# A decoder layer in one kernel: side jobs moved between fill banks, a store issued one pair later, FFN splits 20 slots sooner, one norm on GpSimd

## The edit

- `PE_EXTRA` and its partners on the other engines: most side jobs that stood at "mid" of a slot with `n % 4 == 0` move to "end" of a slot with `n % 4 == 1`; context jobs spread over slots 0 to 13; the routing jobs stand one to three slots sooner; `combine` from slot 60 to 58, adjacency 3 from 58 to 57.
- Top-k steps run from slot 3 to 54 instead of 5 to 57.
- The second split of x^T for tokens of the second half moves from slots 13 and 15 to 17 and 21.
- Six FFN splits move from slots 36, 40, ..., 56 to 16, 20, ..., 36, and their loads with them.
- The store of `combine`, with the `cw` loads behind it, stands behind the weight loads of `q == 14` instead of those of `q == 13`.
- GpSimd makes `v`'s `lo` part of pair 0 before the context parts, and `normalise(0)` before the second context part.
- Norm 1 of batches 0 and 1 goes from ScalarE (slots 39, 40) to GpSimd (slots 38, 39), with no `shift` for them.
- At the end ScalarE takes the roots of batches 0 and 1 before the last `h_hi`, and VectorE their reciprocals before the last `h_lo`; `silu(0)` and `hidden(2, 0)` are issued a step sooner.

```diff
-SPLIT_SLOT = {36 + 4 * i: i for i in range(EARLY)}
+SPLIT_SLOT = {16 + 4 * i: i for i in range(EARLY)}
@@
 PE_EXTRA = {
-    (0, "mid"): [("proj", 0)], (1, "end"): [("proj", 1)], (2, "mid"): [("proj", 2)], (3, "end"): [("proj", 3)],
-    (4, "mid"): [("sims", 0)], (6, "mid"): [("sims", 1)], (8, "mid"): [("sims", 2)], (10, "mid"): [("sims", 3)],
-    (30, "mid"): [("adjacency", 0)], (32, "mid"): [("adjacency", 1)], (46, "mid"): [("turn", 0)], (48, "mid"): [("turn", 1)],
-    (50, "mid"): [("route", 0)], (52, "mid"): [("logits", 0)], (54, "mid"): [("onehot", 0)], (56, "mid"): [("cand", 0)],
-    (42, "mid"): [("adjacency", 2)], (58, "mid"): [("adjacency", 3)], (60, "mid"): [("combine", 0)]}
+    (0, "mid"): [("proj", 0)], (1, "end"): [("proj", 1)], (2, "mid"): [("sims", 0)], (5, "end"): [("proj", 2)], (6, "mid"): [("sims", 1)],
+    (9, "end"): [("proj", 3)], (10, "mid"): [("sims", 2)], (13, "end"): [("sims", 3)],
+    (30, "mid"): [("adjacency", 0)], (34, "mid"): [("adjacency", 1)], (42, "mid"): [("adjacency", 2)],
+    (45, "end"): [("turn", 0)], (46, "mid"): [("turn", 1)], (49, "end"): [("route", 0)], (50, "mid"): [("logits", 0)],
+    (53, "end"): [("onehot", 0)], (54, "mid"): [("cand", 0)], (57, "end"): [("adjacency", 3)], (58, "mid"): [("combine", 0)]}
@@
-TOPK_OF_SLOT = {n: 3 + n % 2 for n in range(5, 35)}
-TOPK_OF_SLOT.update({n: 2 + n % 2 for n in range(36, 58)})
+TOPK_OF_SLOT = {n: 3 + n % 2 for n in range(3, 35)}
+TOPK_OF_SLOT.update({n: 2 + n % 2 if n > 35 else 1 for n in range(35, 55)})
@@ ACT_EXTRA (the other tables follow PE_EXTRA)
-    (13, "end"): [("xt_hi", 1, 0)], (15, "end"): [("xt_hi", 1, 1)],
-    (38, "mid"): [("root", 0, 0)], (39, "mid"): [("norm", 0, 0)], (40, "mid"): [("norm", 0, 1)],
+    (17, "end"): [("xt_hi", 1, 0)], (21, "end"): [("xt_hi", 1, 1)],
+    (38, "mid"): [("root", 0, 0)], (43, "mid"): [("root", 1, 0)], (44, "mid"): [("norm", 1, 0)],
@@ DVE_AFTER
-             45: [("last_stats", 0)], 46: [("last_stats", 1)]}
+             45: [("last_stats", 0)], 46: [("last_stats", 1)], 47: [("last_inverse", 0), ("last_inverse", 1)]}
@@ POOL_EXTRA
-              (54, "end"): [("mask", 0), ("exp", 0)], (57, "end"): [("kept", 0)]}
+              (38, "end"): [("norm", 0)], (39, "end"): [("norm", 1)], (52, "end"): [("mask", 0), ("exp", 0)], (55, "end"): [("kept", 0)]}
@@ SyncE, in the loop over q
-                i = q - 9 + RAW_BUFS
+                i = q - 4 + RAW_BUFS
                 if RAW_BUFS <= i < EARLY:
                     load_wf(i)
-                if q == 13:
+                if q == 14:
                     store_combine(0)
                     for n in range(CW_BUFS):
                         load_cw(n)
@@ GpSimd
+            def norm_first(b):
+                pool.wait_ge(rstd_done[0], 1)
+                for t in (2 * b, 2 * b + 1):
+                    ins = pool.tensor_scalar(xs[:, t, :], xs[:, t, :], mv[:, t, 0:1], rstd[:, t:t + 1], ALU.subtract, ALU.mult)
+                ins.then_inc(normed_pool, 1)
@@
             piece_lo("a", 0)
             piece_lo("b", 0)
+            piece_lo("v", 0)
             pool.wait_ge(wctx_hi_done, 1)
@@
                 if c == 0:
-                    piece_lo("v", 0)
                     piece_lo("a", 1)
+                    normalise(0)
@@ ScalarE, the end
-            hidden_hi(NBLOCKS - 1)
...
-            for b in range(BATCH):
-                last_root(b)
+            last_root(0)
+            last_root(1)
+            hidden_hi(NBLOCKS - 1)
+            last_root(2)
+            last_root(3)
             last_norm(2)
@@ TensorE, behind the slots
             turn_probs(ITEMS - 1)
+            hidden(2, 0)
             project_out(ITEMS // 2 - 2)
             weigh_values(ITEMS - 2)
-            hidden(2, 0)
```

More of the change, by code:

```diff
@@ L81 @@
 A_JOBS = [job for n in range(NBLOCKS) for at in ("gate", "up", "down") for job in PE_BLOCK.get((n, at), [])]
-TOPK_OF_SLOT = {n: 3 + n % 2 for n in range(5, 35)}
-TOPK_OF_SLOT.update({n: 2 + n % 2 for n in range(36, 58)})
+TOPK_OF_SLOT = {n: 3 + n % 2 for n in range(3, 35)}
+TOPK_OF_SLOT.update({n: 2 + n % 2 if n > 35 else 1 for n in range(35, 55)})
 ACT_EXTRA = {
-    (0, "mid"): [("proj_hi", 0)], (1, "end"): [("proj_hi", 1)], (2, "mid"): [("proj_hi", 2)], (3, "end"): [("proj_hi", 3)],
-    (4, "mid"): [("sims", 0)], (6, "mid"): [("sims", 1)], (8, "mid"): [("sims", 2)], (10, "mid"): [("sims", 3)],
-    (5, "end"): [("tanh", 0)], (7, "end"): [("tanh", 1)], (9, "end"): [("tanh", 2)], (11, "end"): [("tanh", 3)],
-    (13, "end"): [("xt_hi", 1, 0)], (15, "end"): [("xt_hi", 1, 1)],
-    (38, "mid"): [("root", 0, 0)], (39, "mid"): [("norm", 0, 0)], (40, "mid"): [("norm", 0, 1)],
-    (43, "mid"): [("root", 1, 0)], (44, "mid"): [("norm", 1, 0)],
-    (46, "mid"): [("turned_hi", 0)], (48, "mid"): [("turned_hi", 1)], (50, "end"): [("logits_t", 0)],
-    (52, "mid"): [("logits", 0)], (54, "mid"): [("exp", 0), ("onehot", 0)], (56, "mid"): [("cand", 0)], (60, "mid"): [("combine", 0)]}
+    (0, "mid"): [("proj_hi", 0)], (1, "end"): [("proj_hi", 1)], (2, "mid"): [("sims", 0)], (5, "end"): [("proj_hi", 2)], (6, "mid"): [("sims", 1)],
+    (9, "end"): [("proj_hi", 3)], (10, "mid"): [("sims", 2)], (13, "end"): [("sims", 3)],
+    (4, "mid"): [("tanh", 0)], (8, "mid"): [("tanh", 1)], (12, "mid"): [("tanh", 2)], (14, "mid"): [("tanh", 3)],
+    (17, "end"): [("xt_hi", 1, 0)], (21, "end"): [("xt_hi", 1, 1)],
+    (38, "mid"): [("root", 0, 0)], (43, "mid"): [("root", 1, 0)], (44, "mid"): [("norm", 1, 0)],
+    (45, "end"): [("turned_hi", 0)], (46, "mid"): [("turned_hi", 1)], (49, "end"): [("logits_t", 0)],
+    (50, "mid"): [("logits", 0)], (52, "mid"): [("exp", 0)], (53, "end"): [("onehot", 0)], (54, "mid"): [("cand", 0)],
+    (58, "mid"): [("combine", 0)]}
 ACT_BEFORE = {4: [("norm", 0, 2), ("norm", 0, 3)], 5: [("norm", 1, 2)], 8: [("exp", 1)]}
@@ L99 @@
 DVE_EXTRA = {
-    (0, "mid"): [("proj_lo", 0)], (1, "end"): [("proj_lo", 1)], (2, "mid"): [("proj_lo", 2)], (3, "end"): [("proj_lo", 3)],
-    (13, "end"): [("xt_lo", 1, 0)], (15, "end"): [("xt_lo", 1, 1)],
-    (30, "mid"): [("symmetric", 0)], (32, "mid"): [("symmetric", 1)],
+    (0, "mid"): [("proj_lo", 0)], (1, "end"): [("proj_lo", 1)], (5, "end"): [("proj_lo", 2)], (9, "end"): [("proj_lo", 3)],
+    (17, "end"): [("xt_lo", 1, 0)], (21, "end"): [("xt_lo", 1, 1)],
+    (30, "mid"): [("symmetric", 0)], (34, "mid"): [("symmetric", 1)],
     (35, "start"): [("add", 0), ("add", 1)], (36, "end"): [("stats", 0, 0)], (37, "end"): [("stats", 0, 1), ("moments", 0, 0)],
[L104 to L108, removed]
+    (38, "end"): [("inverse", 0, 0)], (40, "end"): [("mix", 0)], (41, "end"): [("mix", 1), ("stats", 1, 0)],
+    (42, "mid"): [("symmetric", 2)], (42, "end"): [("stats", 1, 1), ("moments", 1, 0)],
+    (43, "end"): [("inverse", 1, 0), ("shift", 1, 0)], (44, "end"): [("norm", 0)],
+    (45, "end"): [("turned_lo", 0)], (46, "mid"): [("turned_lo", 1)], (50, "end"): [("top", 0)], (51, "end"): [("choose", 0), ("secondary", 0)],
+    (52, "end"): [("sums", 0)], (53, "end"): [("weights", 0)], (54, "end"): [("best", 0)], (55, "end"): [("take", 0, 0)],
+    (56, "end"): [("take", 0, 1)], (57, "end"): [("sum", 0), ("symmetric", 3)]}
 DVE_BEFORE = {4: [("mix", 2), ("mix", 3), ("stats", 1, 2), ("stats", 1, 3), ("moments", 1, 1)]}
@@ L113 @@
              8: [("sums", 1), ("weights", 1)], 9: [("best", 1)], 10: [("take", 1, 0)], 11: [("take", 1, 1)], 12: [("sum", 1)],
-             45: [("last_stats", 0)], 46: [("last_stats", 1)]}
-POOL_EXTRA = {(6, "end"): [("scale", 0)], (8, "end"): [("scale", 1)], (10, "end"): [("scale", 2)], (12, "end"): [("scale", 3)],
-              (54, "end"): [("mask", 0), ("exp", 0)], (57, "end"): [("kept", 0)]}
+             45: [("last_stats", 0)], 46: [("last_stats", 1)], 47: [("last_inverse", 0), ("last_inverse", 1)]}
+POOL_EXTRA = {(6, "end"): [("scale", 0)], (9, "end"): [("scale", 1)], (13, "end"): [("scale", 2)], (15, "end"): [("scale", 3)],
+              (38, "end"): [("norm", 0)], (39, "end"): [("norm", 1)], (52, "end"): [("mask", 0), ("exp", 0)], (55, "end"): [("kept", 0)]}
 POOL_AFTER = {7: [("mask", 1)], 8: [("exp", 1)], 9: [("kept", 1)]}
@@ L265, in program @@
         stats_done, mv_done, std_done, rstd_done, shift_done = sem_each("stats_done mv_done std_done rstd_done shift_done", 3)
-        normed, normed_act, normed_dve = sem_each("normed normed_act normed_dve")
+        normed, normed_pool, normed_act, normed_dve = sem_each("normed normed_pool normed_act normed_dve")
         x2_turned, x2t_hi_done, x2t_lo_done = sem_each("x2_turned x2t_hi_done x2t_lo_done")
@@ L523, in kept_weights @@
                 pool.tensor_tensor(kept[:], sec_w[:], moved[0][:], ALU.subtract).then_inc(kept_done, 1)
-            steps = {"scale": scale, "mask": secondary_mask, "exp": secondary_exp, "kept": kept_weights}
+            steps = {"scale": scale, "norm": norm_first, "mask": secondary_mask, "exp": secondary_exp, "kept": kept_weights}
             def run(found):
@@ L535, in _ @@
```

(23 more changed lines are left out.)

## The computation

```python
x = layernorm(x + attention(x, W_Q, W_K, W_V, W_O))       # 16 heads of 128, causal, softmax
# graph attention on the context; x is used as the adjacency that is mixed in
Q, K = ctx @ Wq.T, ctx @ Wk.T
sim = einsum('bhnd,bhmd->bnm', Q, K) / (sqrt(16) * 4)
mask = sim >= (76th largest of each row)                   # top_k with k = int(256 * 0.3)
A = sigmoid(sim) * mask;  A = (A + A.T) / 2
g = sigmoid(gamma_raw)
x = layernorm(x + (1 - g) * x + g * A)
# mixture of experts: 32 experts of width 96, all computed, weighted by `combine`
p = softmax(x @ gate.T); top-8; 4 primary, 4 secondary, a secondary expert may be
    rerouted to the most similar primary one; combine = weights per token and expert
y = sum over e of (silu(x @ Wg[e].T) * (x @ Wu[e].T)) @ Wd[e].T * combine[:, e]
x = layernorm(x + y)
```

## Baseline

| what | value |
|---|---|
| runs | 573.6, 573.04, 571.15 us; median 573.04 |
| profiled execution | 573.65 us, span 571.9 us, granted TensorE clock 0.975 |
| PE (matmul) busy | 530.5 us, 93% of the span |
| PEld (weight load) busy | 473.0 us, 83% |
| DVE busy | 372.7 us, 65% |
| ACT busy | 317.8 us, 56% |
| POOL busy | 319.5 us, 56% |
| DMA, share of 16 engines' span | 24.5% (hardware queue) |

### Its profile

One profiled execution on the slowest core, in us unless ns is written; L12 is line 12 of the kernel. 1 busy time (PEld: TensorE's weight loads), 2 busy tenths in 40 slices (PEclk: granted clock), 3 DMA queues, 4 the chain that ended last, 5 costly groups with the idle time before them and its releaser, 6 DMA issues.

```text
span 571.9 us, 10295 instructions
## 1 busy us (share of the span) xinstructions
PE 530.5 (93%) x3384; PEld 473.0 (83%) x3384; DVE 372.7 (65%) x988; ACT 317.8 (56%) x753; POOL 319.5 (56%) x348
## 2 busy tenths in 40 slices
PE   8789999999999999899978779989899999999993
PEld 6679899999999988898867668868688888888883
DVE  2346688888778769776888723868954454544565
ACT  5566767767776786976665435775322323323223
POOL 3755767656665757567665334476724565543324
PEclk9889999999999999899999889999899999999998
DMA  6630211122112221221110051244124423211102
GB/s 183 210 107 29 66 57 48 55 75 66 56 48 57 64 61 53 93 70 58 59 30 2 4 176 38 82 139 122 37 79 122 114 93 124 84 67 63 56 19 74
DMA packets 26294, 43.46 MB, mean 76 GB/s; under 512 B 3905, under 2 KB 10177, under 8 KB 26241
## 3 DMA queue, kind: packets, MB, share of 16 engines
q1 hardware_dynamic: 26240, 42.79, 24.5%
HBM read 41.60 MB, written 1.18 MB: 75 GB/s over the span
## 4 chain that ended last, share of the span: by engine, by line
PE 61%; DVE 14%; ACT 14%; issue 6%; DMA 2%; POOL 1%; SPq 1%; POOLq 0%; ACTq 0%; DVEq 0%
PE bank_f L1076 7%; PE bank_f L1078 7%; PE bank_f L1077 7%; PE bank_s L1076 5%; PE bank_s L1078 5%; PE bank_s L1077 5%; PE bank_a L1076 4%; PE bank_a L1078 4%; PE bank_a L1077 4%; ACT probs L624 3%; PE bank_z L1078 2%; PE bank_z L1077 2%; PE bank_z L1076 2%; PE bank_t L1208 2%; ACT qk_hi L593 2%
## 5 line engine op out<-in xcount | busy, mean ns | idle before, releaser
L495 POOL TENSOR_SCALAR probs_n<-probs,inv_sum,zero 128x128 f32<-128x128 f32 (+1 forms) x128 | 64.2, 512 | 104.8 <-DVE inv_sum L817 104.6
L567 POOL TENSOR_TENSOR silu_c<-silu_g,cw 128x512 f32<-128x512 f32 x48 | 63.2, 1317 | 99.6 <-ACT silu_g L742 64.4
L785 DVE TENSOR_TENSOR h_lo<-h_sb,h_hi 128x512 fp32r<-128x512 f32 x48 | 62.4, 1299 | 79.2 <-ACT h_hi L749 79.0
L624 ACT ACTIVATE probs<-s_neg,row_min 128x128 f32<-128x128 f32 (+1 forms) x128 | 57.2, 448 | 97.8 <-DVE row_min L811 97.7
L479 POOL TENSOR_TENSOR wf_lo<-wf_raw,wf_hi 128x768 fp32r<-128x768 f32 x24 | 49.6, 2067 | 3.2 <-ACT wf_hi L646 3.2
L785 DVE TENSOR_TENSOR qk_lo<-bank_f,qk_hi 128x512 fp32r<-128x512 f32 x64 | 44.2, 690 | 7.1 <-ACT qk_hi L593 7.1
L742 ACT ACTIVATE silu_g<-bank_s 128x512 f32<-128x512 f32 x24 | 14.4, 599 | 58.9 <-PE bank_s L1078 58.9
L1076 PE MATMUL bank_f<-wv_hi,xt_hi 128*128 128x256 f32 x128 | 39.5, 309 | 7.7 <-DVE qk_lo L785 4.3
L1076 PE MATMUL bank_a<-wo_hi,z_hi 128*128 128x256 f32 x128 | 39.2, 306 | 7.0 <-DVE z_lo L785 6.9
L479 POOL TENSOR_TENSOR v_lo<-v_raw,v_hi 128x512 fp32r<-128x512 f32 x32 | 41.4, 1293 | 4.7 <-ACT v_hi L605 4.7
L742 ACT ACTIVATE silu_g<-bank_f 128x512 f32<-128x512 f32 x24 | 14.4, 599 | 51.0 <-PE bank_f L1078 51.0
(11 more groups left out here) (238 smaller groups left out, 1910.5 us busy)
## 6 DMA issues: line engine op xcount, KB each, us to landing
wf_raw<-w_ffn SPq DMA_DIRECT2D x24, 384.0 KB, 3.8
cw<-combine_dram SPq DMA_DIRECT2D x32, 192.0 KB, 2.8
raw_a<-w_qk SPq DMA_DIRECT2D x16, 256.0 KB, 2.7
raw_b<-w_qk SPq DMA_DIRECT2D x16, 256.0 KB, 2.6
raw_v<-w_v SPq DMA_DIRECT2D x16, 256.0 KB, 2.6
raw_o<-w_o SPq DMA_DIRECT2D x32, 128.0 KB, 2.2
cw<-combine_dram SPq DMA_DIRECT2D x32, 128.0 KB, 2.8
cw<-combine_dram SPq DMA_DIRECT2D x32, 64.0 KB, 2.7
```

Of the source, the lines that this page charges most:

```text
L495: pool.tensor_scalar(dst[:, part], probs[:, part], inv_sum[:, j:j + 1], zero[:, 0:1], ALU.mult, ALU.add).then_inc(norm_done, 1)
L567: pool.tensor_tensor(silu_c[n % 2][:], silu_g[n % 2][:], cw[n % CW_BUFS][:], ALU.mult).then_inc(silu_c_done, 1)
L624: act.activation(probs[:, part], s_neg[:, part], ACT.Exp, bias=row_min[:, j:j + 1], scale=-1.0, accum_out=row_sum[:, j:j + 1]).then_inc(ex ...
L785: return dve.tensor_tensor(dst, src, hi.bitcast(F32), ALU.subtract)
```

## Measured

Run time went down by 3.9%.

The kernel took 549.75 us after the change (median of 4 runs, 548.77 to 551.07) against 572.1 us before, measured beside it. The ratio is 0.9609, with a 95% interval from 0.9572 to 0.9645, so the change takes 22.4 us off (20.3 to 24.5). The forecast had been 561 us with a range from 554.5 to 568, half the gain.

The account below looks back on a forecast made before the run. TensorE was taken as the bound, busy 530.5 of 571.9 us. Terms of 4 + 4 + 2 + 2 + 1 + 1.5 - 2.5 summed to 12 us off, giving 561 us, range 554.5 to 568.

Parts of the forecast that it names:

- The direction and the bound: Whole kernel: TensorE bounds it, only part of its 41 us standing still and the clock cost can be won; faster 0.90.
- the three stretches that it named: Last attention slots: 7.05, 7.41 and 5.93 us of work in 10 us each, some 13 us of idle time there.
- the clock term: Stretches at clock 0.83 and 0.91 in the last attention slots: fewer halts lift the clock, about 1.5 us won.
- The head: Start of the kernel: V's low part made sooner takes about 2 of the 3.4 us of waiting.
- The store: At q == 13: the last output weights wait behind the store of combine; with the loads ahead, 4 us off.
- The side jobs: Jobs waiting 3.0 and 1.8 us for qk_lo of the late k1 fill: bank free at the new "end", about 4 us.
- plain fills beside moved jobs: Plain fills wait 5.7 us for qk_lo, many beside moved jobs; 2 us taken.
- The fear of collisions: FFN weight splits on GpSimd in full slots and two norms there: 2.5 us lost; 577 us at the strongest slower way.
- The end: Kernel's end: GpSimd's four norms started some 2 us sooner leave the end to batches 2 and 3, about 1 us won.

## Looking back

### Why the prediction was wrong

**The direction and the bound held.** The forecast said that TensorE bounds the kernel, that only its halts and the clock behind them can be won, and that the change wins some of both. It does: idle time fell by 14.9 us and busy time by 7.7 us. It placed 13 us of idle time in the last attention slots; the three stretches that it named for it hold 9.6 us, and 13.3 us is what stands between 290 and 350 us.

**The step that failed is the size of the clock term.** It was taken as 1.5 us, read from two stretches of 10 us at 0.83 and 0.91 at the end of attention. In stretches of 2 us the clock of the kernel before falls in six places: twice in the head (16 to 22 and 36 to 46 us) and four times later. Summed as (1 - clock) times length this costs 11.9 us up to the tail, and after the change 3.4 us. So 8.5 us were won where 1.5 were written down, 5.1 of them in the head and 3.4 at the end of attention; the fall of 7.7 us in busy time says nearly the same, as TensorE stood still in a part of those stretches. Of the 10.4 us by which the gain of 22.4 us passed the forecast of 12, busy time alone accounts for 6.2. The halts had been priced at their length, when the time behind them ran at half speed too. The Trainium skill, on its page "TensorE: Matmul & The Clock Gate", in "HAM oscillation — how this bites in real kernels", has a loop whose waits drop TensorE to its low clock at each step, and takes the extra time as the time at the low clock times (1 - 1.2/2.4). The trace agrees: the clock was 0.50 from 38 to 44 us, which costs 3.0 of the 3.4 us lost behind a halt of 2.63 us.

**The head was the term left out.** The forecast gave it 2 us, for V's low part alone, out of a wait of 3.4 us. (V's low part is the rest of the first value weights, `wv_lo`, which GpSimd makes.) The moves of the context projections were not priced there at all; a wait of 2.6 us for the low part of k, in slot 4, sat hidden in a sum of 5.7 us over six waits, of which 2 us were taken for the whole kernel. VectorE made that low part late, since the last context projection's low part and the low part of the weighed values (`z_lo`) stood ahead of it. In the traces the head gives 10.6 us of lead by slot 5. (The lead of a slot is how much sooner than in the kernel before VectorE begins to mask its scores.) With V's low part alone put first the kernel took 566.1 us against 573.23, 5.5 us less by the ratio, and slot 1 came 3.8 us sooner; with the context jobs alone moved it took 565.88 us, 6.3 us less, and the step from slot 4 to slot 5 fell from 9.25 to 4.02 us. This is the main cause of the measured gain, 10.6 of 22.4 us: two halts near the start, each followed by matmuls at half clock.

**The store was right in its mechanism and too small in size.** The forecast saw that SyncE held the last output weights back behind the store of combine, and took 4 us, the length of the wait. With the store alone moved by one pair of heads the kernel took 566.45 us against 573.23, 6.5 us less by the ratio. The difference is again in the main the low clock at 338 to 342 us (0.53 and 0.62), worth 1.7 us. Nor was it only the store that stood in front: of the 6.3 us between its issue (327.72 us) and that of the weights (333.98), the eight loads of `cw` behind it took 4.56. V's low part, the context jobs and the store together gave 557.77 us, 15.1 of the 22.4 us.

**The side jobs came near their size, but not by the step that was given.** The forecast took 4 us for the waits of the candidates' job (3.0 us) and of combine's (1.8 us), because the bank would be free at the "end" of slots with `n % 4 == 1`, and 2 us for plain fills beside moved jobs. On top of the three edits, routing jobs and top-k brought the kernel from 557.77 to 551.46 us, 4.8 us by the ratios. But neither of the two jobs went to such an end: they stand at "mid" of slots 54 and 58, and it is the jobs from "mid" of slots with `n % 4 == 2` that went there. A job waits for the read-out of the job two before it. For the candidates' job that is now the one-hot turn instead of the late k1 fill, and the wait is gone. For combine's it is now adjacency 3, and the wait stayed at 1.7 us. The one-hot turn and adjacency 3, which do stand at such an end, wait 1.0 and 0.9 us for the low part of a q0 fill. So the bank was not free there. Between slots 42 and 58 the kernel after loses 2.7 us of its lead before it wins 4.8 in the next two slots.

**The fear of collisions was wrong.** 2.5 us had been counted against the change for the FFN splits in full slots and for norms on GpSimd. With the splits put back the kernel took 549.04 us, within the noise the same as with them moved (549.75). One norm on GpSimd takes 1.22 us a tile against 0.59 on ScalarE, and still slot 40 has a lead of 11.2 us with norm 1 on GpSimd, against 10.7 us with the same routing jobs and norm 1 on ScalarE. The Trainium skill's "GPSIMD Engine Reference", in "Elementwise — side-by-side cycle accounting", keeps VectorE for elementwise work, and gives GpSimd 1.96 times its time for a large add. The gap is wider here, 1.22 us against 0.41 for the same norm of 128x256, and it did not matter off the path.

**The end was right.** GpSimd's norms start at 538.94 us, 2.28 us before the first of the last two adds (541.22 and 542.90); before the change they began together with the first of these, at 562.94. The stretch from the last add to the end of the span shrank from 7.3 us (571.9 less 564.60) to 6.4 us (549.3 less 542.90), 0.9 us for 1 forecast. With the routing jobs moved but the old end it was still 7.3 us (549.8 less 542.49), so the end itself made the difference. What norm 1, the end, the FFN splits, the second split of x^T and the sooner hidden(2, 0) have together is 2.5 us by the ratios (0.9652 to 0.9609, whose intervals overlap) and 0.5 us by the profiled spans (549.8 and 549.3). Their other shares stay open.

### What to carry to other kernels

When TensorE is the bound, read its halts in windows of 2 us with the granted clock beside them, and price a halt at its length plus the low-clock stretch behind it; here halts of 2.6 to 4.1 us were worth 3.8 to 5.9 us of lead each. Look at the first and last few slots of a long pipeline one by one, since a sum of waits over the span hides a single large one there. A queue such as SyncE's that mixes loads needed soon with a store that waits for late work should have the loads in front; one turn of its loop too soon cost 6.5 us here. And a side job should be placed by what its read-out puts ahead of the next bank's release on VectorE and ScalarE.

### What was not expected of the hardware

The low clock came in parcels: behind one halt it cost 1.7 us or 3.4 us, and the same code got either. Behind the halt of 2.6 us in slot 4, which the kernel with only V's low part moved still has, it was 3.4 us in the profile before and 1.7 us with that edit. Behind the first halt, of 3.4 us, it was 1.7 us before and 3.4 us in the kernel with the store alone moved (16 to 24 us), whose head is that of before. Not every halt is followed by a drop, either. With the store alone moved, TensorE was busy for 0.87 of 4 us and kept the full clock:

```profile
322.00:324.00 2.00, 0.58 (x6) 1.00 0.24 66
324.00:326.00 2.00, 0.29 (x3) 1.00 0.00 0
```

In the profile before, the clock was 0.50 at 322 to 324 us, in the same slots. Which halt gets a drop shifted from kernel to kernel, so that a lead measured in one trace moves by 1 to 3 us by itself: the kernel with V's low part alone gained 1.3 us between slots 42 and 57, in which its code is that of before.
